# Four token tiles of a two-expert QKV projection computed in place, twelve still sorted by expert

## What was changed

Tiles 0 to 3 are no longer sorted for QKV: their rows come straight from x, each is multiplied by both experts (products 0 to 7), and the two results are scaled with the token's own 0 or 1 for each expert and added in place, so that these tiles need no store and no gather. Tiles 4 to 15 are sorted in one group of 13 slots (products 8 to 20): 21 products for 18. The ranking on DVE runs twice for three times. Eight products move from W0 to W1, the weight splits of the MLP with them, and every m slot moves back: none stands in W1, two in each of W2 to W7 as before, five in MID. In W2 to W7 the MLP steps are laced otherwise with the attention, and POOL issues the scatters of a pair (sort) and the gathers (get) behind the scores of the next pair.

```diff
-Q_FIRST = (0, 4, N_TOK // P)
-QG = len(Q_FIRST) - 1
+N_BOTH = 4
 RANK_EXPERT, RANK_END = 16, 25
-Q_SLOT = [Q_FIRST[g] + g for g in range(QG + 1)]
-N_QS = Q_SLOT[QG]
-Q_PAIRED = 7
+N_SORT = N_TILES - N_BOTH
+N_QX = N_BOTH + N_SORT + 1
+N_QP = 2 * N_BOTH + N_SORT + 1
+X_PAIRED, Q_PAIRED = 2, 4
...
+        def qkv_made(eng, n, t):
+
+            i = index(n, t)
+            if i < N_BOTH:
+                eng.wait_ge(S["qa_out"], 2 * i + 2)
+                eng.wait_ge(S["qb_out"], 2 * i + 2)
+            else:
+                eng.wait_ge(S[f"ld_qkv{t}"], 16 * (n - N_BOTH // TILES) + 16)
...
                 pool="""
-                    x_sort:0 x_sort:1 x_sort:2 x_sort:3 x_sort:4 x_sort:5 x_sort:6 x_sort:7 x_sort:8 x_sort:9
-                    x_sort:10 q_sq:0 q_sq:1 x_sort:11 x_sort:12 x_sort:13 x_sort:14 q_sq:2 x_sort:15 q_sq:3 q_sq:4
-                    q_sq:5 q_sq:6 get:0 get:1 rope:0 rope:1 q_sq:7 q_sq:8 q_sq:9 get:3 q_sq:10 get:2 q_sq:11 q_sq:12
-                    q_sq:13 dense:0 q_sq:14 dense:1 q_sq:15 q_sq:16 rope:2 rope:3 q_sq:17 sort:0 sort:1""",
+                    q_sq:0 q_sq:1 x_sort:4 x_sort:5 rope:0 x_sort:6 rope:1 q_sq:2 x_sort:7 x_sort:8 x_sort:9 x_sort:10
+                    x_sort:11 x_sort:12 x_sort:13 q_sq:3 x_sort:14 x_sort:15 q_sq:4 q_sq:5 q_sq:6 q_sq:7 q_sq:8
+                    dense:0 dense:1 rope:2 rope:3""",
                 pe="""
-                    table:0 rank:0 q_T:0 q_T:1 q_qk:0 q_v:0 q_T:2 q_T:3 q_qk:1 q_v:1 q_T:4 q_v:2 q_qk:2 q_v:3 q_qk:3
-                    q_v:4 q_qk:4 q_T:5 q_T:6 q_v:5 q_v:6 q_qk:5 q_qk:6 q_T:7 q_qk:7 q_v:7 qkT:0 qkT:1 score_a:0 q_T:8
-                    score:0 score_a:1 q_v:8 q_qk:8 score:1 q_T:9 probT:0 q_v:9 q_qk:9 pv:0 q_T:10 probT:1 ctxT:0
-                    q_v:10 q_qk:10 q_T:11 pv:1 dense:0 q_v:11 ctxT:1 h1T:0 q_T:12 q_qk:11 q_v:12 cproj:0 cscore_a:0
-                    cscore:0 dense:1 q_qk:12 q_T:13 cprobT:0 h1T:1 q_v:13 cproj:1 q_qk:13 q_T:14 cscore_a:1 cscore:1
-                    cpv:0 q_v:14 q_qk:14 q_T:15 cprobT:1 cctxT:0 q_v:15 cpv:1 q_T:16 q_qk:15 q_v:16 cctxT:1 q_qk:16
-                    q_T:17 cdense:0 cdense:1 q_qk:17 q_v:17 fold:0""",
+                    rank:0 q_T:0 q_T:1 q_v:0 q_qk:0 q_qk:1 q_v:1 q_qk:2 table:0 q_v:2 q_T:2 q_qk:3 q_v:3 q_qk:4 q_v:4
+                    qkT:0 qkT:1 score_a:0 score:0 score_a:1 score:1 q_qk:5 probT:0 q_v:5 probT:1 q_T:3 pv:0 q_v:6
+                    q_qk:6 ctxT:0 q_v:7 q_qk:7 pv:1 dense:0 q_T:4 ctxT:1 h1T:0 q_v:8 q_qk:8 q_T:5 cproj:0 dense:1
+                    cscore_a:0 q_v:9 cscore:0 q_T:6 q_qk:9 h1T:1 cproj:1 q_v:10 cprobT:0 cscore_a:1 cscore:1 q_qk:10
+                    cpv:0 q_T:7 cprobT:1 q_v:11 cctxT:0 cpv:1 q_T:8 q_qk:11 cdense:0 cctxT:1 q_v:12 cdense:1 q_qk:12""",
...
             ("W1", dict(
...
                 pool="""
-                    get:5 get:4 m_sq:0 dense:2 dense:3 rope:4 sort:2 rope:5 sort:3""",
+                    sort:0 sort:1 q_sq:9 q_sq:10 q_sq:11 q_sq:12 q_sq:13 q_sq:14 q_sq:15 dense:2 q_sq:16 dense:3 get:4
+                    get:5 rope:4 rope:5""",
                 pe="""
-                    qkT:2 qkT:3 score_a:2 score:2 score_a:3 score:3 probT:2 probT:3 pv:2 pv:3 ctxT:2 ctxT:3 dense:2
-                    dense:3 h1T:2 cproj:2 miT:0 h1T:3 cscore_a:2 cproj:3 cscore:2 gu0:0 gu1:0 cscore_a:3 cprobT:2
-                    cscore:3 hT0:0 gu2:0 cpv:2 cprobT:3 cctxT:2 hT1:0 cdense:2 cpv:3 down:0 cctxT:3 cdense:3""",
+                    qkT:2 q_T:9 qkT:3 score_a:2 score:2 q_qk:13 q_v:13 score_a:3 probT:2 q_T:10 score:3 pv:2 q_v:14
+                    ctxT:2 q_T:11 q_qk:14 q_v:15 dense:2 q_qk:15 q_T:12 probT:3 q_v:16 pv:3 q_qk:16 q_T:13 h1T:2
+                    ctxT:3 cproj:2 q_v:17 q_qk:17 q_T:14 dense:3 q_v:18 cscore_a:2 q_T:15 cscore:2 q_qk:18 q_v:19
+                    h1T:3 q_qk:19 q_T:16 cproj:3 q_qk:20 q_v:20 cscore_a:3 cscore:3 cprobT:2 cprobT:3 cpv:2 cpv:3
+                    cctxT:2 cdense:2 cctxT:3 cdense:3 fold:0""",
             )),
...
             ("W3", dict(
                 sp="""
-                    m_in:3 m_in:4 load_ca:8 m_out:3 load_x:8 m_out:4""",
+                    m_in:2 m_in:3 load_ca:8 load_x:8 m_out:2 m_out:3""",
...
                 pool="""
-                    get:9 m_sq:3 get:8 m_sq:4 dense:6 dense:7 rope:8 sort:6 rope:9 sort:7""",
+                    m_sq:2 sort:4 sort:5 get:8 get:9 dense:6 dense:7 m_sq:3 rope:8 rope:9""",
                 pe="""
-                    qkT:6 qkT:7 score_a:6 score:6 score_a:7 score:7 miT:3 gu0:3 probT:6 gu1:3 probT:7 pv:6 hT0:3 pv:7
-                    ctxT:6 gu2:3 ctxT:7 dense:6 hT1:3 dense:7 h1T:6 down:3 cproj:6 miT:4 h1T:7 cscore_a:6 cproj:7
-                    cscore:6 gu0:4 gu1:4 cscore_a:7 cprobT:6 cscore:7 hT0:4 gu2:4 cpv:6 cprobT:7 cctxT:6 hT1:4
-                    cdense:6 cpv:7 down:4 cctxT:7 cdense:7""",
+                    qkT:6 qkT:7 miT:2 score_a:6 score:6 score_a:7 score:7 gu0:2 gu1:2 probT:6 probT:7 pv:6 gu2:2 pv:7
+                    hT0:2 ctxT:6 hT1:2 ctxT:7 dense:6 down:2 h1T:6 dense:7 cproj:6 miT:3 cscore_a:6 h1T:7 cscore:6
+                    gu0:3 cproj:7 gu1:3 cprobT:6 cscore_a:7 cscore:7 hT0:3 gu2:3 cpv:6 cprobT:7 hT1:3 down:3 cpv:7
+                    cctxT:6 cctxT:7 cdense:6 cdense:7""",
             )),
...
             ("MID", dict(
...
                 pool="""
-                    m_sq:13 m_sq:14 m_sq:15 m_sq:16""",
+                    sort:14 sort:15 m_sq:12 m_sq:13 m_sq:14 m_sq:15 m_sq:16""",
                 pe="""
-                    miT:13 gu0:13 gu1:13 gu2:13 miT:14 miT:15 hT0:13 gu0:14 hT1:13 gu1:14 down:13 hT0:14 gu2:14 gu0:15
-                    gu1:15 hT1:14 down:14 miT:16 gu2:15 gu0:16 hT0:15 hT1:15 gu1:16 gu2:16 down:15 hT0:16 hT1:16 mem:0
-                    down:16 mem:1 mem:2 mem:3 mem:4 mem:5 mem:6 mem:7""",
+                    miT:12 gu0:12 gu1:12 gu2:12 hT0:12 mem:0 hT1:12 down:12 miT:13 miT:14 gu0:13 gu1:13 gu2:13 gu0:14
+                    miT:15 hT0:13 hT1:13 gu1:14 gu2:14 down:13 gu0:15 hT0:14 hT1:14 gu1:15 gu2:15 down:14 miT:16
+                    hT0:15 hT1:15 gu0:16 gu1:16 down:15 gu2:16 hT0:16 mem:1 hT1:16 down:16 mem:2 mem:3 mem:4 mem:5
+                    mem:6 mem:7""",
             )),
...
             def q_in(n, t):
-                r = index(n, t)
-                g, k = q_group(r)
-                part = x_group(min(Q_FIRST[g] + k + 1, Q_FIRST[g + 1] - 1))
-                sp.wait_ge(S[f"sx{part}"], 16 * (2, 2, 12)[part])
-                if r >= len(xq):
-                    sp.wait_ge(S["q_ss"], r + 1 - len(xq))
-                    sp.wait_ge(S["qT_ps"], r + 1 - len(xq))
-                sp.dma_start(xq[r % 3][:, :], slot_rows(x_rows, r)).then_inc(S[f"ld_q{r % 3}"], 16)
+                s = index(n, t)
+                if s >= N_BOTH:
+                    sp.wait_ge(S["sx"], 16 * N_SORT)
+                if s >= len(xq):
+                    sp.wait_ge(S["q_ss"], s + 1 - len(xq))
+                    sp.wait_ge(S["qT_ps"], s + 1 - len(xq))
+                sp.dma_start(xq[s % 3][:, :], sorted_rows(d["x"], s) if s < N_BOTH else sorted_rows(x_rows, s - N_BOTH)).then_inc(S[f"ld_q{s % 3}"], 16)
...
 
             def rank2(n, t):
-                slot_experts(0, q_tiles(0), 0, expert_q)
+                slot_experts(N_BOTH, N_SORT, 0, expert_q)
 
             def rank3(n, t):
-                token_slots(0, q_tiles(0), 0, slot_q)
+                token_slots(N_BOTH, N_SORT, 0, slot_q)
 
             def rank4(n, t):
                 dve.wait_ge(S["rank_step"], RANK_END)
-                place_in_expert(Q_FIRST[1], q_tiles(1), RANK_END)
+                place_in_expert(0, N_TILES, RANK_END)
 
             def rank5(n, t):
-                slot_experts(Q_FIRST[1], q_tiles(1), RANK_END, expert_q)
+                slot_experts(0, N_TILES, RANK_END, expert_i)
 
             def rank6(n, t):
-                token_slots(Q_FIRST[1], q_tiles(1), RANK_END, slot_q)
-
-            def rank7(n, t):
-                dve.wait_ge(S["rank_step"], 2 * RANK_END)
-                place_in_expert(0, N_TILES, 2 * RANK_END)
-
-            def rank8(n, t):
-                slot_experts(0, N_TILES, 2 * RANK_END, expert_i)
-
-            def rank9(n, t):
-                token_slots(0, N_TILES, 2 * RANK_END, slot_i)
+                token_slots(0, N_TILES, RANK_END, slot_i)
 
...
             def q_out(n, t):
                 r = index(n, t)
+                s = q_source(r)
+                dve.wait_ge(S["q_r"], q_scaled(s))
+                if s >= N_BOTH:
+                    dve.wait_ge(S["qv_ps"], r + 1)
+                    if s >= N_BOTH + 2:
+                        dve.wait_ge(S[f"st_q{r % 2}"], 16 * ((s - N_BOTH) // 2))
+                    dve.tensor_scalar(qrow[r % 2][:, 2 * H:3 * H], q_banks(r)[1], q_rstd[:, s:s + 1], None, ALU.mult).then_inc(S["qb_out"], 1)
+                    return
+                both = qkv_t[s % 2]
+                if r % 2 == 0:
+                    dve.wait_ge(S["qv_ps"], r + 1)
```

(175 more changed lines are left out.)

306 lines of the change are left out of this document (136 added, 170 removed).

## What the kernel has to compute

```python
# x: (32, 64, 256) -> 2048 tokens = 16 tiles of 128; two sequences a tile
x = rms_norm(hidden_states, ln_in_w)
mixed = jnp.where(vm, x @ v_qkv, x @ l_qkv)          # expert by token, (256, 768) each
q, k, v = ...; q, k = apply_rotary(q, k, ...)
ctx = sdpa(q, k, v, causal=True)
hidden_states = residual + jnp.where(vm, ctx @ v_dense, ctx @ l_dense)
... cross attention on 128 features, cdense ...
mi = rms_norm(hidden_states, ln_post_attn_w)
v_out = silu(mi @ v_gate) * (mi @ v_up) @ v_down      # 688 wide; l_out the same
hidden_states = hidden_states + jnp.where(vm, v_out, l_out)
# second layer: memory attention, gate, rms_norm of every token
```

## Baseline

| | |
|---|---|
| median of 3 runs | 505.46 us (504.27 to 507.94) |
| profiled execution, its own time | 507.53 us |
| its span | 505.6 us |
| mean granted clock of TensorE | 0.975 |
| PE, DVE, ACT, POOL busy | 427.9, 356.0, 252.4, 140.7 us |

### Profiler output for the unedited kernel

One profiled execution on the slowest core, in us unless ns is written; L12 is line 12 of the kernel. 1 busy time (PEld: TensorE's weight loads), 2 busy tenths in 40 slices (PEclk: granted clock), 3 DMA queues, 4 the chain that ended last, 5 costly groups with the idle time before them and its releaser, 6 DMA issues.

```text
span 505.6 us, 10872 instructions
## 1 busy us (share of the span) xinstructions
PE 427.9 (85%) x3810; PEld 332.7 (66%) x3810; DVE 356.0 (70%) x829; ACT 252.4 (50%) x710; POOL 140.7 (28%) x252
## 2 busy tenths in 40 slices
PE   1075788897898998999899899899899799989992
PEld 1054567675766776777677586687677589577782
DVE  3972686887578868869769778887887556136674
ACT  0454475763364555555446446455455334455762
POOL 3474333124015013112310401501301110245322
PEclk9997899999799999999999999999999989999998
DMA  7686878324002111210310301311100103122111
GB/s 219 229 273 210 282 227 254 116 105 158 12 22 85 43 33 43 74 43 16 101 43 1 117 12 32 92 35 34 52 3 12 42 22 112 50 69 80 57 43 62
DMA packets 29491, 44.43 MB, mean 88 GB/s; under 512 B 4224, under 2 KB 22528, under 8 KB 29440
## 3 DMA queue, kind: packets, MB, share of 16 engines
q1 hardware_dynamic: 25792, 31.12, 19.0%
q0 software_dynamic: 3648, 12.62, 7.8%
HBM read 27.34 MB, written 16.38 MB: 86 GB/s over the span
## 4 chain that ended last, share of the span: by engine, by line
PE 60%; DVE 19%; ACT 7%; issue 6%; POOL 3%; DMA 2%; another core or an unknown queue 0%; POOLq 0%; SPq 0%; ACTq 0%; DVEq 0%
PE xyz L1458 7%; PE xyz L1499 5%; DVE E L1112 5%; DVE mx L1110 4%; PE xyz L1485 4%; PE b_ps L1612 4%; PE b_ps L1372 3%; PE b_ps L1373 3%; PE b_ps L1374 3%; PE xyz L1372 2%; POOL x_rows L1294 2%; PE xyz L1697 2%; PE xyz L1373 2%; PE xyz L1374 2%; PE b_ps L1615 2%
## 5 line engine op out<-in xcount | busy, mean ns | idle before, releaser
L1110 DVE TENSOR_REDUCE mx<-xyz 128x8 f32<-128x512 f32 x64 | 43.7, 683 | 20.4 <-PE xyz L1458 20.4
L1458 PE MATMUL xyz<-kT,qT 32*64 32x128 f32 (+1 forms) x768 | 42.4, 320 | 8.4 <-PE xyz L1458 5.2
L1112 DVE TENSOR_TENSOR E<-xyz,mx 128x512 f32<-128x512 f32 x64 | 44.3, 692 | 2.2
L1485 PE MATMUL xyz<-cst,E 128*128 128x128 f32 x256 | 36.3, 279 | 5.1 <-ACT E L802 2.8
L1612 PE MATMUL b_ps<-w_gu_hi,ms_hi 128*128 (+2 forms) x90 | 37.1, 413 | 3.9 <-ACT ms_hi L826 3.4
L1499 PEld LDWEIGHTS xyz<-vb,kT 128*64 128x64 f32 x1024 | 33.8, 142 | 7.4 <-issue 7.2
L1332 POOL TENSOR_TENSOR mvar<-mss,pow_eps 128x1 f32<-128x1 f32 x17 | 3.2, 187 | 125.9 <-ACT m_sqr L818 125.8
L1499 PE MATMUL xyz<-vb,kT 128*64 128x18 f32 (+1 forms) x1024 | 37.0, 223 | 0.1
L1485 PEld LDWEIGHTS xyz<-cst,E 128*128 128x128 f32 x256 | 28.1, 140 | 13.2 <-ACT E L802 5.6
L258 POOL TENSOR_TENSOR qk<-E 128x256 f32<-128x256 f32 x16 | 13.6, 851 | 82.5 <-DVE E L1092 82.2
L1458 PEld LDWEIGHTS xyz<-kT,qT 32*64 32x64 f32 x768 | 20.2, 130 | 23.0 <-PE xyz L1458 9.6
(11 more groups left out here) (316 smaller groups left out, 1229.3 us busy)
## 6 DMA issues: line engine op xcount, KB each, us to landing
qkv_rows<-qrow SPq DMA_DIRECT2D x18, 384.0 KB, 2.6
xq<-x_rows SPq DMA_DIRECT2D x18, 128.0 KB
xm<-h_rows SPq DMA_DIRECT2D x17, 128.0 KB
h_rows<-xm SPq DMA_DIRECT2D x17, 128.0 KB
x_sb<-in_x_dram SPq DMA_DIRECT2D x8, 256.0 KB, 2.9
out_dram<-over_gu_lo SPq DMA_DIRECT2D x16, 128.0 KB
kT<-in_x_dram SPq DMA_DIRECT2D x2, 512.0 KB, 7.8
E<-in_x_dram SPq DMA_DIRECT2D x2, 512.0 KB, 8.5
```

Of the source, the lines that this page charges most:

```text
L1110: dve.tensor_reduce(mx[:, t, heads], s, AX.X, ALU.max).then_inc(max_ready, 1)
L1112: dve.tensor_tensor(E[t][:, b * 512:(b + 1) * 512].rearrange("p (h k) -> p h k", k=SEQ), s, mx[:, t, heads].unsqueeze(2).to_broadcast([P, ...
L1458: last = pe.matmul(xy[t][q, hp, o:o + w], qT[t][rows, c, q], kT[t][rows, (2 * c + b) * w:(2 * c + b + 1) * w], start=not masked, stop=True ...
L1485: last = pe.transpose(xy[t][:, a // 4, (a % 4) * P:(a % 4 + 1) * P], E[t][:, a * P:(a + 1) * P], ident)
```

## Measured

Run time went up by 3.4%.

| | before | after |
|---|---|---|
| median | 506.62 us (10 runs, 504.27 to 509.59) | 523.81 us (10 runs, 522.24 to 526.98) |
| ratio | | 1.0343, 95% interval 1.0313 to 1.0374 |
| span of the profiled execution | 505.6 us | 523.6 us |
| mean granted clock of TensorE | 0.975 | 0.953 |
| PE, DVE, ACT, POOL busy | 427.9, 356.0, 252.4, 140.7 us | 445.9, 357.7, 248.5, 130.8 us |

What follows compares the result with a forecast made beforehand. TensorE was taken to set the pace from 62 us on; -16 us in the opening, +9 for the MLP slot moved to MID and about -2 in the steady pairs gave 496.5 us, 488 to 505 in 8 of 10 cases.

Steps and rivals of the forecast that it cites:

- The opening: Way to W2: with the sort out, pair 0's attention starts at about 39 us for 62; W1 ends at 142 for 158.
- The slot of 128 tokens of the MLP that moved to the end: MLP slot from W1 returns in MID at 8 to 9 us, but fills the wait ahead of 405 us.
- The steady pairs: Steady pairs: new order and moved indirect transfers worth perhaps half a microsecond a pair, about -2 us in all.
- The strongest way to the other side: Opening bound by vector engine, pair 0 at 50 us, 1 us lost per steady pair: 514 us; slower by over 1%: 0.10.
- the three terms: Way to W2 -16 us, steady pairs about -2, MLP slot returned in MID +9.

## Review

### Why the prediction was wrong

The main cause, outright: POOL (the engine that issues the indirect DMAs) now issues two scatters and two gathers back to back just while TensorE runs the next pair's attention scores, and the completion of the last group of scores that falls into this train is not reported until all four are issued. Of the five stages W2 to W6, which hold one pair of tiles each, TensorE stands idle for 3.6 to 4.1 us in each of the last four, and its granted clock averages 0.93 to 0.96 there for 1.00. With the scatters held back until the scores are done, and nothing else altered, the kernel took 493.45 us, where the changed kernel took 523.81. That is faster than the kernel before as run beside it (509.38 us; ratio 0.9695, interval 0.9633 to 0.9757). With only POOL's order in the kernel before altered to such a burst, that kernel took 528.44 us in one run, and a pair went from 40.7 to 44.4 us. What in the chip holds the report back is not shown.

Point by point:

- The opening. The prediction let the attention start at about 39 us and W2 (the third pair) at 142, for 158. Measured: pair 0's first key transposes at 29.5 us and W2 at 136.3, for 157.5 in the kernel before. The mechanism held (four tiles need no sort, the scatters run beside the attention), and the gain was 21 us where 16 were forecast, three extra products included. The forecast put the start of the attention 9.5 us too late; the two pairs and their products behind it took 106.8 us for the 103 that were reckoned.
- The slot of 128 tokens of the MLP that moved to the end. It was put at 8 to 9 us. From the start of W7 to the end the changed kernel takes 154.1 us for 144.4, 9.7 more, with a score wait of 1.9 us in it; with the scatters held it takes 151.9, so 7.5 more than before.
- The steady pairs. Here is the step that failed: the new order and the moved indirect transfers were said to be worth half a microsecond a pair, because TensorE had only 2.9 us of idle time in each. Measured: 46.6 us a pair on the average for 40.7, 5.9 more, 29.5 us in the five stages. The half microsecond itself was right: with the scatters held a pair takes 40.2 us in W3 to W6. The prediction priced the move by what it might take away and not by what it would stand beside.
- The strongest way to the other side was thought to be an opening bound by the vector engine, with pair 0 starting at 50 us, and 1 us lost in each pair. Pair 0 started at 29.5; the loss was in the pairs, six times as large, and of another kind.

With the scatters held, the three terms (the way to W2, W2 to W6, the rest) are -19.6, -1.9 and +7.5 us, so -14.0, where -16, -2 and +9, so -9, were forecast: 491.6 us of span for 505.6. The forecast of 496.5 us was a fair one for a kernel without the collision.

The sign was there beforehand. In the kernel before, TensorE's waits list one of 1.9 us at the scores that ended "remote", at 124 us, and the timeline shows two gathers back to back beside it; the chain of waits has the same 1.8 us as "another core or an unknown queue" in a program that has one core. The change made that place the pattern of the pairs.

The other part of the loss is the clock. W3 to W6 took 186.2 us in the changed kernel and 160.7 with the scatters held, 25.5 more: 15.1 us are the waits, and 11.7 us are clock (1 less the granted clock, times the length of the stage, summed), which together is a little more than the whole. In each of these four stages the clock fell to the lower of its two levels, 1.2 GHz, while TensorE stood in the wait or within 0.3 us of its end, and with the scatters held it did not fall there at all. The wait of 1.9 us in W7 was not followed by such a fall. The Trainium skill says in "TensorE: Matmul & The Clock Gate", Part 1, that the gate has two levels and that an idle TensorE falls back to the lower; the trace agrees, with 0.93 in a stage that has the wait (W3) and 1.00 in the same stage without it.

In W2 the clock averages 0.89, which is 5.2 us, but it fell at 139.4 us, 1.1 us ahead of the first scatter; TensorE had been busy 1.6 of the 3.1 us before. The kernel with the scatters held has a drop as long, 10 us ahead in time. So this drop is not shown to be the collision's, and what moved it stays open.

### What to carry to other kernels

When indirect DMAs are moved on their engine, look at which matmuls TensorE runs while they are issued, and keep a train of them away from matmul groups whose completion another step waits for at once; short groups on part of the array lost most here. A "remote" wait in a program of one core is not noise: look up which semaphore it is, when its last instruction ended, and what another engine did until the update came. When such transfers are moved again, check what stands behind them in their engine's order: with two gathers put ahead of a small norm on POOL, TensorE's waits behind that norm rose from 4.7 to 12.7 us, and the kernel took 518.4 us where holding the scatters gave 493.5.

### What the runs showed of the hardware

- TensorE goes on issuing while its completions are held. In the opening of the changed kernel product matmuls and transposes that ended at 38.0 to 39.6 us were reported at 41.6 to 43.1 us, 0 to 1.6 us after a train of scatters had ended, while DVE and ACT stood waiting for them, ACT for 6.6 us. What is late is the report, to TensorE's own wait as well as to the others'.
- How late depends on more than the number issued. Beside scores (32 by 64, 16 matmuls in 0.67 us) reports were 0.7 to 0.9 us late with one or two indirect DMAs in a row in the steady stages of the kernel before, 1.8 to 1.9 with two elsewhere, and 3.6 to 4.1 with four in W3 to W6 of the changed kernel, but 1.1 with four in its W2. Beside the product with the values (128 by 64, 32 in 1.13 us) a train of seven held one report for 4.5 us.
- Full-size matmuls are not exempt. With the scatters held, trains of four beside 128 by 128 matmuls kept TensorE waiting for no more than 0.5 us. But in the second layer of the kernel before, where only 128 by 128 matmuls run, a transpose over at 445.11 us was reported at 446.40, 1.1 us after the last of a train, and ACT waited 1.8 us:

```profile
444.32 0.95 POOL L1354 DMA_INDIRECT over_gu_hi<-h_rows,slot_i  x1 [0.30 <-issue]
...
444.67 0.44 PE L1663 MATMUL xyz<-cst,over_gu_hi 128*128 128x128 f32 x2
...
446.42 0.38 ACT L865 ACTIVATE over_w<-xyz 128x256 f32<-128x256 f32 x1 [1.80 <-PE xyz L1663]
```

- The Trainium skill, "SBUF — State Buffer", section "Who interferes with whom", says that DMA never contends with a compute engine and that "PE and ACT never wait on anyone". It speaks of memory ports. These runs do not show which part of the chip is shared here, but TensorE and ACT do wait beside indirect DMAs issued by POOL, TensorE up to 4.1 us at a time.
- What makes a group liable (its tile, the quick succession of its matmuls, or where it falls in the train) was not tried, and the mechanism stays open.
